# Full attention between two stacks, turned into one pipeline over its 32 row tiles

### What is the reference?

```python
def _L0_attn_ref(input_sequence, Wk, bk, gk, betak, Wq, bq, gq, betaq, Wv, bv, gv, betav):
    values = _proj_ln(input_sequence, Wv, bv, gv, betav)     # x @ W + b, layer norm, gain, shift
    k = _proj_ln(input_sequence, Wk, bk, gk, betak)
    q = _proj_ln(input_sequence, Wq, bq, gq, betaq)
    scores = jnp.einsum('blc,bLc->blL', k, q)
    attn = jax.nn.softmax(scores, axis=-1)
    out = jnp.einsum('blL,bLc->blc', attn, values)
    return out + input_sequence

x = x + 0.5 * _L0_ffn_ref(_layernorm(x, axis=-1), ...)       # first stack, DEPTH = 2 layers
x = x + _L0_attn_ref(_layernorm(x, axis=-1), ...)            # full attention
x = x + 0.5 * _L0_ffn_ref(_layernorm(x, axis=-1), ...)       # second stack
```

### Which lines change?

The loop over sequences is gone. Every engine runs one unrolled loop over 32 row tiles g. `prepared(g, j)` names the sequence whose piece j of the preparation falls into slot g: piece 0 of a sequence lies nine tiles ahead of its first row tile, piece 8 one ahead. Keys, queries, values and the sum to which the output is added have two buffers each, by the parity of the sequence. All pieces of the preparation go through the one 512-column bank `VB`, in halves of four tiles; the products with v always go to `OB`. The layer norms of the attention move from VectorE to ScalarE, as scale and shift, with the shift made on GpSimd. ScalarE moves the whole of the turned probabilities where VectorE moved half of them, and the maximum is negated in its own instruction. The second stack's loads no longer wait for all stores; they wait for the store of their own sequence, and the last sequence's output is normalised after the second slot of the second stack.

```diff
@@ -74,7 +74,7 @@
         eng.wait_ge(sem, count)
-def pipeline(step, stack):
+def pipeline(step, stack, after_two=None):
     def tile_of(g):
@@ -91,6 +91,23 @@
     for g in range(LAST + 2):
         step(tile_of(g), burst_of(g), burst_of(g - 1))
+        if g == 1 and after_two:
+            after_two()
+AHEAD = TILES + 1
+ROWS = SEQS * TILES
+def row(g):
+    return (g, *divmod(g, TILES)) if 0 <= g < ROWS else None
+def prepared(g, j):
+    s, r = divmod(g + AHEAD - j, TILES)
+    return s if r == 0 and 0 <= s < SEQS else None
 def build(nc, x_in, w_attn, b_attn, kq_gain, v_gain, wqkv, qk_gain, wo_in, ln_gb, w1_in, b1_in, w2_in,
...
         w1_of = [(w_1[:, 0, :], w_1[:, 1, :]),
                  tuple(buf[:].rearrange("p b n -> p (b n)")[:, 0:2 * HID] for buf in (q_r, k_r))]
         y_T = q_r[:].rearrange("p b n -> p (b n)")
+        z = act2[:].rearrange("p a b c -> p (a b c)").rearrange("p (i m) -> p i m", i=TILES)
+        k_T = (rope_c[:], kT[:].rearrange("d c s k -> d (c s k)"))
+        q_T = (rope_s[:], sq[:])
+        v_n = (v_g[:], qT[:].rearrange("p b c t -> p (b c t)").rearrange("p (t c) -> p t c", c=DIM))
+        x_o = (x_2, x_2b)
         def fr(ap):
...
                             need(sp, s_st, (first - 1 + n) * 32 + 16)
+                        if j == 0 and l == 0 and k == 1:
+                            sp.wait_ge(g_new[s], 16)
...
@@ -481,7 +523,14 @@
                     load_ffn(0, whole=False)
                     sp.wait_ge(g_sto, 16 * SEQS)
                     sp.wait_ge(s_st, 16)
-                iteration(0)
+                def last_of_attention():
+                    attention_stores(SEQS - 1)
+                    sp.wait_ge(g_o, ROWS)
+                    for s in range(SEQS - 1):
+                        sp.wait_ge(g_mid[s], 16)
+                        sp.dma_start(tokens(kept[s]), rows(mid[s])).then_inc(g_fin[s], 16)
+                iteration(0, [(2, last_of_attention)] if k else ())
                 if k == 0:
                     sp.wait_ge(s_rope[TILES - 1], 1)
...
             def attention_loads(s):
+                need(sp, g_x1, s)
                 sp.dma_start(x_att[:], rows(x_in[s])).then_inc(g_ld, 16)
                 sp.dma_start(x_b2[:], rows(stream[DEPTH, s, 1:, :])).then_inc(g_ld, 16)
-            def attention(s, more):
-                if more:
-                    sp.wait_ge(g_x1, s + 1)
-                    attention_loads(s + 1)
+            def attention_stores(s):
                 sp.wait_ge(g_x2, (s + 1) * TILES)
-                sp.dma_start(rows(mid[s]), x_2[:]).then_inc(g_sto, 16)
-                sp.wait_ge(g_y, s * 2 + (SEQS + 2))
-                sp.dma_start(rows(stream[0, s, 1:, :]), x_new[:]).then_inc(g_sto, 16)
+                sp.dma_start(rows(mid[s]), x_o[s % 2][:]).then_inc(g_mid[s], 16)
+                sp.wait_ge(g_on, s + 1)
+                sp.dma_start(rows(stream[0, s, 1:, :]), x_new[:]).then_inc(g_new[s], 16)
             attention_loads(0)
...
             load_ffn(0)
-            with sp.Fori(0, SEQS - 1) as s:
-                attention(s, True)
-            attention(SEQS - 1, False)
-            sp.wait_ge(g_sto, SEQS * 3 * 16)
-
+            for s in range(1, SEQS):
+                attention_loads(s)
             for s in range(SEQS - 1):
-                sp.dma_start(tokens(kept[s]), rows(mid[s])).then_inc(g_fin[s], 16)
+                attention_stores(s)
+            sp.wait_ge(g_x1, SEQS)
             stack(1)
             stack_done(sp, 1)
...
@@ -744,55 +789,93 @@
             pipeline(step(0), 0)
             stack_done(pe, 0)
...
+            def projected(s, i):
+                if i == 0:
+                    pe.wait_ge(g_yT, s * 2 + 2)
+                else:
+                    pe.wait_ge(g_z, s * TILES + i)
+                mm(VB[:, 0:384], y_T[:, i * P:i * P + P],
+                   w_kqv[:, :, :].rearrange("p a b -> p (a b)"), start=True, stop=True).then_inc(g_pr, 1)
+            def y_turned(s, half):
+                if half == 0:
+                    pe.wait_ge(g_yn, s + 1)
+                    need(pe, g_kT, s * 4)
+                else:
+                    pe.wait_ge(g_yT, s * 2 + 1)
+                for i in range(HALF):
+                    last = transpose(VB[:, i * P:i * P + P], y_in[:, half * HALF + i, :])
                 last.then_inc(g_ty, 1)
...
+            def z_turned(s, m, half):
+                n = 2 * m + half
+                if half == 0:
                     pe.wait_ge(g_zn, s * 3 + (m + 1))
...
+                if n:
+                    pe.wait_ge(g_kT, s * 4 + n)
+                else:
+                    pe.wait_ge(g_z, s * TILES + TILES)
+                for i in range(HALF):
+                    last = transpose(VB[:, i * P:i * P + P], z[:, half * HALF + i, m * DIM:m * DIM + DIM])
+                last.then_inc(g_tk, 1)
+            for g in range(-AHEAD, ROWS + 2):
+                if t := row(g):
+                    g, s, i = t
+                    dst = QK if g % 2 else SC
+                    if i == 0:
+                        pe.wait_ge(g_kT, s * 4 + 4)
+                    need(pe, g_p, g - 1)
+                    for m in range(2):
+                        last = mm(dst[:, m * 512:m * 512 + 512], k_T[s % 2][:, i * P:i * P + P],
+                                  q_T[s % 2][:, m * 512:m * 512 + 512], start=True, stop=True)
+                    last.then_inc(g_s, 1)
+                if (s := prepared(g, 2)) is not None:
+                    y_turned(s, 1)
+                if (s := prepared(g, 3)) is not None:
+                    projected(s, 1)
+                if (s := prepared(g, 4)) is not None:
+                    projected(s, 4)
+                if (s := prepared(g, 5)) is not None:
+                    projected(s, 7)
+                if (s := prepared(g, 7)) is not None:
+                    z_turned(s, 0, 1)
+                if (s := prepared(g, 8)) is not None:
+                    z_turned(s, 1, 1)
+                if t := row(g - 1):
+                    k, s, i = t
+                    pe.wait_ge(g_p, k + 1)
+                    need(pe, g_pT, k)
+                    for m in range(TILES):
+                        last = transpose(TT[:, m * P:m * P + P], probs[:, k % 2, m, :])
+                    last.then_inc(g_tp, 1)
+                if (s := prepared(g, 3)) is not None:
+                    projected(s, 2)
+                if (s := prepared(g, 4)) is not None:
+                    projected(s, 5)
+                if t := row(g - 2):
+                    k, s, i = t
+                    pe.wait_ge(g_pT, k + 1)
+                    need(pe, g_x2, k)
+                    if i == 0:
+                        pe.wait_ge(g_vg, s * 2 + 2)
+                    src = pT2 if k % 2 else pT
+                    for m in range(TILES):
+                        last = mm(OB[:, 0:DIM], src[:, m, :], v_n[s % 2][:, m, :], start=(m == 0), stop=(m == TILES - 1))
+                    last.then_inc(g_o, 1)
+                if (s := prepared(g, 1)) is not None:
+                    y_turned(s, 0)
+                if (s := prepared(g, 2)) is not None:
+                    projected(s, 0)
+                if (s := prepared(g, 3)) is not None:
+                    projected(s, 3)
+                if (s := prepared(g, 4)) is not None:
+                    projected(s, 6)
+                if (s := prepared(g, 6)) is not None:
+                    z_turned(s, 0, 0)
+                if (s := prepared(g, 7)) is not None:
+                    z_turned(s, 1, 0)
+            pe.wait_ge(g_x2, ROWS)
             pipeline(step(1), 1)
...
@@ -993,73 +1079,87 @@
             pipeline(step, 0)
             stack_done(dve, 0)
-            with dve.Fori(0, SEQS) as s:
-
-                lot, rs = s * 3 + SEQS, s * 5 + SEQS
-                dve.wait_ge(g_ld, s * 32 + 32)
...
+            def shifted_in(s, i):
+                dve.wait_ge(g_pr, s * TILES + (i + 1))
+                if i == 0:
+                    need(dve, g_tk, s * 4)
+                    need(dve, g_vg, s * 2 - 1)
+                v.tensor_tensor(z[:, i, :], VB[:, 0:384], b_kqv[:], ALU.add).then_inc(g_z, 1)
+            def z_stats(s, i):
+                dve.wait_ge(g_z, s * TILES + (i + 1))
                 for m in range(3):
...
+                    last = stats(z[:, i, m * DIM:m * DIM + DIM], KQV + m * TILES + i)
+                if i == TILES - 1:
+                    last.then_inc(g_stk, 1)
+            for g in range(-AHEAD, ROWS + 3):
+                if (s := prepared(g, 3)) is not None:
+                    shifted_in(s, 0)
+                    shifted_in(s, 1)
+                    z_stats(s, 0)
+                if (s := prepared(g, 4)) is not None:
+                    shifted_in(s, 3)
+                    shifted_in(s, 4)
+                    z_stats(s, 3)
+                if (s := prepared(g, 5)) is not None:
+                    shifted_in(s, 6)
+                    shifted_in(s, 7)
+                    z_stats(s, 6)
```

(268 more changed lines are left out.)

61 lines of the change are left out of this document (removed).

### Where does the old version spend its time?

The page is one execution under the profiler, slowest core; times in us unless marked ns, Lnnn a source line. Parts: engine busy times, 40 slices in busy tenths (PEclk is TensorE's granted clock), DMA queues, the critical chain, the costliest instruction groups (busy, mean ns, idle before and its releaser), DMA issues.

```text
span 1894.4 us, 44270 instructions
## 1 busy us (share of the span) xinstructions
PE 1534.4 (81%) x15864; PEld 1241.7 (66%) x15864; DVE 1391.3 (73%) x3642; ACT 1102.6 (58%) x2291; POOL 1091.3 (58%) x1090
## 2 busy tenths in 40 slices
PE   1889999978999999656747658899998889999984
PEld 1677777767777777535535446777776777777763
DVE  6687979776879797355665647979796778788773
ACT  1576767666767676312213216767676667677671
POOL 3686858565858585131221217858585658577660
PEclk9899999989999999878879779999999999999997
DMA  8142212222222121031010022212223222212113
GB/s 272 45 121 49 52 45 64 56 78 67 53 49 51 49 51 38 18 125 45 0 44 22 0 72 49 55 45 51 50 61 89 51 67 50 51 42 55 43 35 113
DMA packets 183659, 112.32 MB, mean 59 GB/s; under 512 B 86720, under 2 KB 164128, under 8 KB 182944
## 3 DMA queue, kind: packets, MB, share of 16 engines
q1 hardware_dynamic: 183456, 109.65, 22.1%
HBM read 43.41 MB, written 23.42 MB: 35 GB/s over the span
## 4 chain that ended last, share of the span: by engine, by line
PE 51%; DVE 26%; issue 7%; ACT 6%; SPq 3%; DMA 3%; POOL 2%; DVEq 0%; POOLq 0%; ACTq 0%
PE QK L332 9%; PE TO L568 9%; PE QK L568 5%; PE TO L635 5%; DVE rope_c L932 5%; DVE o_n L957 4%; DVE rope_s L937 4%; PE TO L332 3%; DVE top L878 3%; PE SC L609 3%; DVE h2n L944 3%; PE TO L681 2%; PE TO L735 2%; PE VB L735 2%; ACT probs L1080 2%
## 5 line engine op out<-in xcount | busy, mean ns | idle before, releaser
L1080 ACT ACTIVATE probs<-SC,shift,qgain 128x128 f32<-128x128 f32 x1024 | 389.6, 480 | 102.4 <-DVE shift L886 102.1
L1204 POOL TENSOR_TENSOR ve<-mv,epsilon 128x1 f32<-128x1 f32 x128 | 24.3, 190 | 400.3 <-DVE mv L923 400.3
L332 PE MATMUL QK<-w_qkv,hT 128*128 128x512 f32 x768 | 222.1, 426 | 20.9 <-DMA w_qkv<-qkv_d 11.4
L932 DVE TENSOR_TENSOR rope_c<-QK,rope 128x512 f32<-128x512 f32 x256 | 175.7, 686 | 78.5 <-PE QK L332 75.8
L1217 POOL TENSOR_TENSOR rnorm<-clip,mhalf 128x8 f32<-128x8 f32 x128 | 210.9, 1648 | 12.8 <-DVE clip L895 12.6
L1226 POOL TENSOR_TENSOR qgain<-clip,mhalf 128x8 f32<-128x8 f32 x128 | 209.2, 1635 | 0.0
L568 PE MATMUL TO<-ident,probs 128*128 128x128 f32 x1280 | 189.0, 275 | 17.9 <-ACT probs L1080 11.2
L878 DVE TENSOR_REDUCE top<-SC 128x4 f32<-128x512 f32 x256 | 174.7, 682 | 31.7 <-PE SC L609 31.4
L1231 POOL TENSOR_TENSOR q_r<-rope_c,rope_s 128x512 f32<-128x512 f32 x128 | 163.0, 1273 | 49.3 <-DVE rope_s L937 49.3
L937 DVE TENSOR_TENSOR rope_s<-QK,rope 128x256 f32<-128x256 f32 x512 | 191.0, 415 | 0.0
L568 PEld LDWEIGHTS TO<-ident,probs 128*128 128x128 f32 x1280 | 152.3, 141 | 57.4 <-issue 27.4
(11 more groups left out here) (135 smaller groups left out, 3818.7 us busy)
## 6 DMA issues: line engine op xcount, KB each, us to landing
v_prev<-v_own SPq DMA_DIRECT2D x256, 130.0 KB, 2.3
x_att<-stream SPq DMA_DIRECT2D x128, 64.0 KB, 2.3
h<-stream SPq DMA_DIRECT2D x256, 32.0 KB, 1.9
stream<-x_new SPq DMA_DIRECT2D x32, 256.0 KB
w_qkv<-qkv_d SPq DMA_DIRECT2D x3, 1536.0 KB, 7.9
h<-x_mid SPq DMA_DIRECT2D x128, 32.0 KB
h<-x_mid SPq DMA_DIRECT2D x128, 31.8 KB
rope<-rope_d SPq DMA_DIRECT2D x24, 128.0 KB, 3.1
```

Of the source, the lines that this page charges most:

```text
L332: last = mm(dst, fr(left(a)), fr(right(b)), start=(k == 0), stop=(k == 2))
L932: v.tensor_tensor(qk(rope_c[:])[:, m], src, rope[:, i, m, 0:1, :].to_broadcast([P, HEADS, DH]), ALU.mult)
L1080: last = nc.scalar.activation(probs[:, b, hd, :], SC[:, hd * P:hd * P + P], ACT.Exp, bias=shift[:, b, hd:hd + 1], scale=qgain[:, b, hd % 4 ...
```

### How long did it take before?

| what | value |
|---|---|
| time, median of 3 | 1897.68 us (1894.85 to 1900.1) |
| profiled execution: its own time, and its span | 1896.57 us, 1894.4 us |
| busy share over the span: TensorE, VectorE, ScalarE, GpSimd | 81%, 73%, 58%, 58% |
| mean granted TensorE clock | 0.945 |
| granted clock in 880 to 900 us (a preparation) and 860 to 880 us (a softmax) | 0.60, 1.00 |
| first stack ends, second stack's first projection | about 803 us, 1125.93 us |

### What was predicted before the run?

Preparation was taken as a serial chain, the softmax as bound by TensorE at 4.38 us a row tile. 44 + 140 + 3 x 22 + 8 = 258 us instead of 316.8, a gain of 59: 1838 us, range 1812 to 1862.

### Did it help?

Faster: a run takes 2.4% less time than it did.

The changed kernel takes 1852.32 us (median of 4, 1851.99 to 1854.09) against 1898.18 us before: a ratio of 0.9762, 95% interval 0.9745 to 0.9779, 45.9 us less. The profiled execution took 1851.99 us with a span of 1850.2 us.

What follows compares the result with a forecast made beforehand.

Steps and rivals of the forecast that it cites:

- One preparation exposed, the others hidden, the loads early: Between the stacks: only one preparation stays exposed, three run among row tiles, second-stack loads are already there; gain 59 us.
- the stretch between the stacks: From the first half-step sum to the second stack's first projection: 258 us instead of 316.8.
- The first preparation: The one exposed preparation lengthens from 32.4 to about 44 us, through the one 512-column bank and normalisations on ScalarE.
- one engine working at a time: Preparation before the change: a 32.4 us chain through VectorE, GpSimd and TensorE, without engines working together.
- Rows with preparation: Softmax row tiles: 140 us for 32, plus 22 for each of three hidden preparations.
- The wait for ScalarE's bursts: TensorE waits for 3 us normalisation bursts at turns of y and z; 14 us stall on each of three sequences.
- Drain and start of the second stack: After the last scores: drain and store no longer hold the second stack, 6 us, plus 2 for the last normalisation.
- The last normalisation: Output normalisation of the last sequence on ScalarE, at the end of the stretch between the stacks: 2 us.
- The way to lose that was named: Pieces wait through one bank, clock falls to 0.60 over 24 row tiles: 105 us more, about 1,940; slower 0.05.

### Why the prediction came near, and which terms were off

**Main cause.** The kernel became 45.9 us faster because three of four preparations now run among the row tiles of the sequence before. With the pieces kept but run one sequence after the other, the kernel took 1918.5 us (two runs, 9 us apart), 66.2 more than the change and 20 more than before. The second part is the second stack's early loads: with that stack held until all was stored, the kernel took 1868.4 us, so they are worth 16.0. By subtraction, 45.9 = 66.2 + 16.0 - 36.3: if the early loads are worth as much without the overlap, the rearrangement that makes the overlap possible costs some 36 us by itself. That is a balance. In the serial run a preparation took 48 to 49 us where the kernel before took 32.4; but the next half-step sum began 3.5 us after the end of a sequence's last scores instead of 13.7, as it no longer waits for the last row tile and the output's layer norm (the kernel before first, then the serial run):

```profile
869.31 1.73 PE QK L772 x4
...
884.75 1.14 DVE x_mid L1000
...
882.31 1.72 PE QK L833 x4
...
887.54 1.13 DVE x_mid L1141
```

**One preparation exposed, the others hidden, the loads early.** This mechanism was forecast and held. A gain of 59 us was forecast and 46 came; the stretch between the stacks was put at 258 us and took 271.6. Three terms were too small, by 4.9, 5.9 and 2.8 us.

**The first preparation: 44 us forecast, 48.9 measured.** The reasons given, the one 512-column bank and normalisations on ScalarE, were at work, but the price was short by 4.9. The forecast read the preparation before as one engine working at a time. In fact its engines' busy times add up to 50.9 us in 32.4 (TensorE 14.4, VectorE 22.5, ScalarE 3.4, GpSimd 10.6; columns as in the windows view above):

```profile
809.16:841.52 32.36, 14.41 (x40) 8.44 (x40) 22.49 (x107) 3.43 (x3) 10.59 (x10) 0.63 0.42 140
```

In the kernel before, the eight projections used the two 512-column halves of `QK` in turn and ran almost without a gap, 9.1 us, while VectorE added the bias to the ones that were done; with the change each projection waits for the bias addition before it (first row before, second after):

```profile
820.14 9.14 PE L756 MATMUL QK<-w_kqv,q_r 128*128 128x384 f32 x16 [1.11 <-ACT q_r L1074]
...
824.55 1.65 PE L797 MATMUL VB<-w_kqv,q_r 128*128 128x384 f32 x2 [0.65 <-DVE act L1087]
```

A step takes 2.30 us, of which the projection is 1.66, and from the first projection to the first normalisation of k it took 22.7 us (822.25 to 844.98) instead of 14.5 (820.14 to 834.61). Turning k and q in halves through the same bank took 6.7 us after the normalisations instead of 2.9; the forecast had not named that. The granted clock was lower as well: 0.50 throughout, 1.2 GHz, against a mean of 0.63 before. No run separates the clock's part from the bank's.

**Rows with preparation: 206 us forecast for all 32 row tiles, 211.9 measured.** The forecast was 140 us for the rows and 22 for each hidden preparation, 8 of it TensorE's work and 14 stall. That this came within 6 us is in part luck, as two errors offset each other. The totals from the first scores to the end of the last, with the change and with seven of eight ScalarE normalisations left out, are these:

```profile
857.97:1069.87 211.90, 176.68 (x954) 128.77 (x955) 96.39 (x353) 126.72 (x239) 56.52 (x68) 0.89 0.08 23
...
850.49:1030.59 180.10, 165.45 (x954) 122.32 (x955) 97.47 (x364) 84.10 (x127) 58.45 (x71) 0.96 0.11 32
```

TensorE was idle for 211.9 - 176.7 = 35.2 us, where 42 were forecast. Its busy time rose by about 39 us over rows at 4.38 us each, where 24 were forecast: the 24 were estimated at the higher clock, and the granted clock over the rows was 0.89. (The stretch ends with the last scores, 2.6 us short of a whole row tile.) The wait for ScalarE's bursts was named, and it is the largest cost that a run shows. Without seven of eight normalisations the kernel took 1812.8 us, 39.5 less. Of this the row tiles gave 31.8: 20.6 of TensorE's idle time, and 11.2 of its busy time, as the clock rose to 0.96. The first preparation gave 6.2.

A burst of eight takes 3.1 us on ScalarE. The norm of the output, which the forecast counted among the normalisations but gave no wait of its own except at the end, is in the way as well: it stands ahead of the norm of k, with 1.59 us of the chain in two of the sequences. The first row tile was the slowest: its scores took 3.79 us at a clock of 0.50, against 1.72 at 1.00, and the second scores started 10.5 us after them, behind the norm of the next y.

**Drain and start of the second stack: 8 us forecast, 10.8 measured.** The loads were there, but from the last scores a maximum, an exponential, a turn, a product and the sum still follow in single file, 9.5 us, before the first turn of the second stack. The last normalisation, put at 2 of the 8, falls behind that point: from its first projection to the end the second stack took 769.5 us, against 768.5 before.

**The way to lose that was named came only in a small part.** It had the clock fall to 0.60 over 24 row tiles, for 105 us. TensorE stayed busy for 80 to 87% of the overlapped stretches, and the granted clock there was 0.93, 0.89 and 0.86. It was at the lower level, 0.50, in the first row tile, after a preparation at 0.50, and again for some microseconds after TensorE had stood idle behind a burst (the wait before a turn, then the windows that follow):

```profile
903.99 0.66 PE L613 MATMUL VB<-ident,act 128*128 128x128 f32 x4 [3.37 <-ACT kT L1267]
...
904.00:908.00 4.00, 4.00 (x21) 4.00 (x22) 0.00 (x0) 2.72 (x4) 0.00 (x0) 0.57 0.00 0
...
922.94 1.11 PE L613 MATMUL VB<-ident,gelu 128*128 128x128 f32 x4 [4.35 <-ACT gelu L1255]
...
922.90:928.00 5.10, 5.06 (x12) 2.88 (x13) 0.50 (x1) 0.60 (x1) 0.32 (x1) 0.50 0.00 0
```

The 11.2 us of busy time that went away with most of the bursts are an estimate of what this cost.

**Where the work sits.** VectorE takes 2.15 us for eight normalisations when GpSimd is idle, and ScalarE 3.1. Yet with y, k, q and v back on VectorE the kernel took 1842.8 us, only 9.6 less, in part since the norm of y took 5.5 to 6.0 us in each of the three hidden preparations while GpSimd scaled and shifted v; that is 10.6 us more than three bursts of 2.15. The move to ScalarE costs time and avoids that meeting. What an order without either would give was not tried.

In the trace one normalisation of 128 columns on ScalarE takes 485 ns, and a burst of eight 3.08 us, 385 ns each. This agrees with the Trainium skill, "ScalarE: Activation LUTs", section "What ACT_TABLE_LOAD costs": about 186 ns fixed plus 0.833 ns an element, about 93 ns more for each per-partition pointer, and an overlap of about 93 ns between successive ones. By that page of the Trainium skill a tile of 128 columns with two pointers takes 479 ns and follows the last by 386, an estimate.

### What carries over to other kernels?

Overlapping a serial preparation with a saturated stage is worth the preparation minus what its pieces add there; price both, by a run with the same pieces in series. Where an in-order engine feeds the critical loop, its busy share does not tell what its bursts cost: ScalarE was busy for 64% of the span and 57% of the overlapped stretches, and leaving out seven eighths of its normalisations still gave 39.5 us. How much of that is the length of a burst, and how much the work itself, was not separated. An estimate of added work on TensorE needs the clock that the stage will be granted, as the idle time that the new pieces bring can lower it. Cutting a shared bank's use into pieces that fit the loop makes the one exposed pass slower, so that pass may deserve its own form.

### What did the runs show of the hardware?

In the run with the norms on VectorE, a normalisation of 128 columns (one tensor in, two per-partition scalars) took a median of 335 ns and at most 2495 ns, in these rows of the first two bursts among the row tiles:

```profile
L910 DVE TENSOR_SCALAR gelu<-x_mid,mv_g,rs_g x16: 332/335/2495, 858.2 to 919.5; 128x128 f32<-128x128 f32 x16
```

The figures after the colon are the shortest, median and longest in ns. Two of each eight are long, 1.6 to 2.5 us, and each ends within 0.1 us of the end of a GpSimd product or sum of 1024 columns, 2.34 us each. Eight in a row took 5.54 us beside two of those and 2.15 us beside none. The meeting was seen in the trace and not isolated by a run. It fits the Trainium skill, "SBUF — State Buffer", section "Who interferes with whom": the two engines share a pair of ports, a VectorE operation in a two-port mode needs it for its whole length, and whichever comes second blocks fully. Whether these operations ran in such a mode no run here shows. In the trace VectorE was the one that waited each time, also where its row starts 0.07 us ahead of GpSimd's (915.85 against 915.92).
